# A mixture-of-experts layer gets a separate table for its first eight blocks, from the counts of half of the tokens

## The edit

Blocks 0 to 7 get their own table (`first_*`), made between the choosing of groups 1 and 2 from `half`, the block counts of the first two groups; the main table then has only the other 39 blocks, and four classes of blocks where it had five. ScalarE reads the first table before the last group's rows are copied. TensorE no longer waits for the main table before the first four pairs. The order of the weights' splitting (`weights_hi`, `weights_lo`) and of `split_biases` changes with it, and the warm-up products ahead of the experts fall from 20 to 6.

```diff
+    CLASSES = 4
+    BOUNDS = 5
+    LATER = NB - EARLY
+    PAIRS_EARLY = EARLY // 2
-    WARM_START, WARM_W, WARM_RANKS, WARM_SIZE, WARM_TABLE, WARM_EXPERTS = 11, 4, 8, 8, 8, 20
+    WARM_START, WARM_W, WARM_RANKS, WARM_SIZE, WARM_TABLE, WARM_EXPERTS = 11, 4, 10, 8, 8, 6
...
# ScalarE
+            gelu(3, 1)
+            act_e.preload_act_table(ACT.Sigmoid)
+            act_e.wait_ge(s_first_table, 1)
+            rows = table_values(mybir.EngineType.Activation, table[0:1, 0, :], 0, EARLY, XROWS - P)
+            rows_landed = act_e.value_load(wait_early[0:1, 0:1], min_val=1, max_val=2)
+            rows_by_token(3)
...
-            act_e.wait_ge(s_table, 1)
-            rows = table_values(mybir.EngineType.Activation, table[0:1, 0, :], 0, EARLY, XROWS - P)
             for g in range(NG // 2):
                 act_e.wait_ge(s_disp[g], 16 * TOPK * GT)
             act_e.wait_ge(s_rows, rows_landed)
...
# TensorE
+            def first_places():
+                pe.wait_ge(s_first_size, 1)
+                nc.tensor.matmul(first_pre_ps, before[:, :], first_size, start=True, stop=True)
...
+            def first_table():
+                pe.wait_ge(s_lg, NG - 1)
+                pe.wait_ge(s_first_own, 1)
+                nc.tensor.matmul(first_row_ps, ones_f[:, :], first_row[:, :], start=True, stop=True)
+                nc.tensor.matmul(first_exp_ps, expert, first_owner[:, :], start=True, stop=True)
...
             for g in range(NG):
+                if g == NG - 1:
+                    pe.wait_ge(s_first_table, 1)
                 logits(g)
...
+                if g == NG - 2:
+                    first_table()
...
+            load_owners(0, EARLY)
             warm_up(WARM_RANKS, bank[3])
...
-            pe.wait_ge(s_table, 1)
             warm_up(WARM_EXPERTS, bank[3])
             transpose_y(0)
             pe.wait_ge(s_gub, 32)
-            pe.wait_ge(s_blk_e, 1)
...
             for p in range(PAIRS):
+                if p == PAIRS_EARLY:
+                    pe.wait_ge(s_table, 1)
+                    pe.wait_ge(s_blk_e, 1)
                 if p + 1 < PAIRS:
                     transpose_y(p + 1)
...
# VectorE
             weights_lo(2, 3)
+            split_biases()
             choose(1)
             place(1)
...
-            split_biases()
+            after(nc.vector.tensor_tensor(first_pieces[:, :, :], first_parts[:, :, :],
+                                          half[:, :].unsqueeze(1).broadcast_to([V, 2, 2]), ALU.mult))
...
             weights_lo(4)
+            dve.wait_ge(s_first_pre, 1)
...
             choose(2)
             weights_lo(5)
+            dve.wait_ge(s_first_ps, 1)
+            nc.vector.tensor_scalar(table[0:1, 0, 0:EARLY], first_row_ps, float(DUMMY), None, ALU.add).then_inc(s_rows, 1)
...
+            nc.vector.tensor_copy(table[0:1, 1, 0:EARLY], first_exp_ps).then_inc(s_first_table, 1)
             place(2)
...
             weights_lo(6)
+            weights_lo(7)
             choose(3)
...
-            weights_lo(7, 8)
-            weights_lo(*range(9, CHUNKS))
...
             y_lo(0)
+            weights_lo(8)
             for p in range(PAIRS):
...
+                if p <= 1:
+                    weights_lo(9 + p)
                 activate(p)
+                if p == 0:
+                    weights_lo(11)
```

More of the change, by code:

```diff
@@ L116, in adaln_moe_ffn @@
         upto = sb("upto", [V, PARTS_READ])
-        parts = sb("parts", [V, 2, CLASSES])
-        vcol = sb("vcol", [V, 4])
-        expert, row0, vtmp, vtmp2 = (vcol[:, n:n + 1] for n in range(4))
+        parts = sb("parts", [V, 2, BOUNDS])
+        first_parts = sb("first_parts", [V, 2, 2])
+        vcol = sb("vcol", [V, 3])
+        expert, row0, vtmp = (vcol[:, n:n + 1] for n in range(3))
         pad = sb("pad", [P // PAD_ROWS, PAD_ROWS, RW])
@@ L145, in adaln_moe_ffn @@
         half = sb("half", [V, 2])
-        bounds = sb("bounds", [V, CLASSES])
-        early, soon, to_half, to_most, all_blocks = (bounds[:, n:n + 1] for n in range(CLASSES))
+        bounds = sb("bounds", [V, BOUNDS])
+        early, soon, to_half, to_most, all_blocks = (bounds[:, n:n + 1] for n in range(BOUNDS))
         room_left = sb("room_left", [V, 1])
         fillable = sb("fillable", [V, 1])
-        pieces = sb("pieces", [V, 2, CLASSES])
+        pieces = sb("pieces", [V, 2, BOUNDS])
+        first_pieces = sb("first_pieces", [V, 2, 2])
+        first = sb("first", [V, 6])
+        first_size, first_low, first_from, first_to, first_base, first_taken = (first[:, n:n + 1] for n in range(6))
+        first_started = sb("first_started", [V, EARLY])
+        first_owner = sb("first_owner", [V, EARLY])
+        first_row = sb("first_row", [V, EARLY])
         size_low = sb("size_low", [V, 2])
@@ L232, in adaln_moe_ffn @@
         s_rows = sem("s_rows")
-        s_blocks = sem("s_blocks")
+        s_first_size = sem("s_first_size")
+        s_first_pre = sem("s_first_pre")
+        s_first_own = sem("s_first_own")
+        s_first_ps = sem("s_first_ps")
+        s_first_table = sem("s_first_table")
         s_fill = sem("s_fill")
@@ L272, in adaln_moe_ffn @@
         cnt_ps = bank[5][0:V, 64:64 + NG - 1]
-        before_ps = bank[5][0:V, 72:73]
+        first_pre_ps = bank[5][0:V, 72:73]
+        first_full_ps = bank[5][0:1, 76:77]
+        first_row_ps = bank[4][0:1, 96:96 + EARLY]
+        first_exp_ps = bank[4][0:1, 104:104 + EARLY]
+        first_blk_e_ps = bank[4][:, 112:112 + EARLY]
+        first_bias_ps = bank[4][:, 120:120 + EARLY]
+        first_taken_ps = bank[4][0:V, 128:129]
         cap_ps = bank[0][0:V, 0:1]
-        early_ps = bank[0][0:1, 4:6]
+        soon_ps = bank[4][0:1, 132:133]
         pre_ps = bank[4][0:V, 64:65]
         ends_ps = bank[4][0:1, 72:72 + E]
[L278 to L282, removed]
+        row_ps = bank[5][0:1, 96:96 + LATER]
+        exp_ps = bank[5][0:1, 152:152 + LATER]
+        has_ps = bank[5][0:1, 208:208 + PARTS_READ * 2 * (PAIRS - PAIRS_EARLY)].rearrange("p (n b) -> p n b", n=PARTS_READ)
+        blk_e_ps = bank[5][:, 360:360 + LATER]
+        bias_of_ps = bank[5][:, 416:416 + LATER]
         ygT_ps = [bank[i][:, :].rearrange("p (j c s) -> p j c s", j=2, c=HC) for i in range(2)]
@@ L472, in _ @@
             nc.gpsimd.tensor_tensor(vtmp, late[:, 1:2], late[:, 2:3], ALU.add).then_inc(s_const, 1)
[L473 to L478, removed]
+            pool.wait_ge(s_const, 28)
@@ L485, in _ @@
+            nc.gpsimd.tensor_scalar(first_parts[:, 1, 0:1], of_class[:, 1:2], 1.0, None, ALU.mult).then_inc(s_const, 1)
+            nc.gpsimd.tensor_tensor(vtmp, vtmp, late[:, 3:4], ALU.add).then_inc(s_const, 1)
+            pool.wait_ge(s_const, 36)
             nc.gpsimd.tensor_scalar(vtmp, vtmp, float(-E), None, ALU.mult).then_inc(s_const, 1)
-            pool.wait_ge(s_const, 35)
+            pool.wait_ge(s_const, 37)
             nc.gpsimd.tensor_tensor(expert, expert, vtmp, ALU.add).then_inc(s_const, 1)
-            pool.wait_ge(s_const, 36)
+            pool.wait_ge(s_const, 38)
@@ L566, in _ @@
             act_e.wait_ge(s_cbias, 1)
[L567 to L582, removed]
+            gelu(0, 0)
+            gelu(0, 1)
+            weights_hi(1)
+            weights_hi(2)
+            rows_by_token(0)
+            weights_hi(3)
+            gelu(1, 0)
+            weights_hi(4)
+            gelu(1, 1)
+            copy_xT(2)
+            weights_hi(5)
+            rows_by_token(1)
+            weights_hi(6)
+            weights_hi(7)
+            gelu(2, 0)
+            weights_hi(8)
+            gelu(2, 1)
+            copy_xT(3)
+            weights_hi(9)
+            rows_by_token(2)
+            weights_hi(10)
+            gelu(3, 0)
+            weights_hi(11)
+            gelu(3, 1)
[4 more added lines that the diff above has]
+            rows_by_token(3)
             act_e.wait_ge(s_ldif, 1)
@@ L793, in _, with load_owners @@
                         transpose_x(g + 2)
+                    if g == NG - 3:
+                        first_places()
+            owners = {}
+            def load_owners(lo, hi):
+                for r, value in enumerate(table_values(mybir.EngineType.PE, table[0:1, 1, :], lo, hi - lo, E - 1), lo):
+                    owners[r] = value
+            load_owners(0, EARLY)
             warm_up(WARM_RANKS, bank[3])
@@ L799, in _ @@
             nc.tensor.matmul(pre_ps, before[:, :], size, start=True, stop=True)
-            nc.tensor.matmul(early_ps, of_class[:, 0:1], bounds[:, 0:2], start=True, stop=True)
+            nc.tensor.matmul(soon_ps, of_class[:, 0:1], soon, start=True, stop=True)
             nc.tensor.matmul(ends_ps, cnt[:, NG - 2:NG - 1], ident[0:V, 0:E], start=True, stop=True).then_inc(s_pre, 1)
@@ L806, in _ @@
             for n in range(PARTS_READ):
-                nc.tensor.matmul(has_ps[:, n, 0:NB], upto[:, n:n + 1], owner[:, :], start=True, stop=True)
+                nc.tensor.matmul(has_ps[:, n, 0:LATER], upto[:, n:n + 1], owner[:, :], start=True, stop=True)
```

(76 more changed lines are left out.)

54 lines of the change are left out of this document (28 added, 26 removed).

## The program it belongs to

```python
y      = gelu(x @ W.T + fc_bias + lowrank(x) / (H * R) + cond)     # per batch
logits = y @ router_weight                                         # T x 16
topk_w, topk_i = top_k(logits, 2);  topk_w = softmax(topk_w)
gu     = einsum('th,ehf->tef', y, gate_up) + gate_up_bias          # 256 -> 256
gate, up = minimum(gu[..., ::2], 7), clip(gu[..., 1::2], -7, 7)
act    = (up + 1) * gate * sigmoid(1.702 * gate)
out    = sum over the two experts of topk_w * (act @ down[e] + down_bias[e])
return x + out
```

## Baseline

| | before |
|---|---|
| time, median (range) | 157.05 us (156.06 to 157.44) |
| profiled execution: time, span | 157.04 us, 154.6 us |
| TensorE busy | 127.6 us, 83% |
| VectorE, ScalarE, GpSimd busy | 95.6, 70.8, 97.8 us |

### Profiler output for the unedited kernel

How to read it: one execution, slowest core, us unless ns; L and a number is a source line. 1 busy time by engine, 2 the same in 40 slices (tenths; PEclk the granted TensorE clock), 3 DMA queues, 4 the chain that set the end, 5 groups by cost and what they waited for, 6 DMA issues and landing times.

```text
span 154.6 us, 3303 instructions
## 1 busy us (share of the span) xinstructions
PE 127.6 (83%) x950; PEld 113.3 (73%) x950; DVE 95.6 (62%) x290; ACT 70.8 (46%) x136; POOL 97.8 (63%) x136
## 2 busy tenths in 40 slices
PE   5999998997998113999999999899999999985100
PEld 5766575764987103999999999899989999984000
DVE  0153759889678930476656556555655669995870
ACT  3336678687480010344465464456546445543000
POOL 7874647787777987740775566556556665675720
PEclk9999999999789955699999999999999999999555
DMA  3999999942222999892797462624521696782771
GB/s 82 300 331 345 348 348 355 365 154 88 88 103 103 297 291 278 248 322 78 208 303 233 149 183 98 209 70 140 152 91 33 181 380 257 221 284 71 230 246 68
DMA packets 26272, 32.18 MB, mean 208 GB/s; under 512 B 5002, under 2 KB 21614, under 8 KB 26256
## 3 DMA queue, kind: packets, MB, share of 16 engines
q1 hardware_dynamic: 19136, 20.40, 43.9%
q0 software_dynamic: 3792, 8.43, 15.2%
q10 hardware_dynamic: 3328, 3.15, 6.3%
HBM read 19.14 MB, written 14.73 MB: 219 GB/s over the span
## 4 chain that ended last, share of the span: by engine, by line
PE 63%; DVE 12%; issue 8%; DMA 7%; POOL 3%; ACTq 2%; ACT 1%; DVEq 0%; POOLq 0%
PE bank L831 20%; PE bank L852 9%; PE bank L818 7%; PE bank L711 6%; PE bank L721 4%; PE bank L826 3%; PE bank L848 3%; PE bank L840 3%; POOL pair_results L523 3%; DMA yrow<-pair_results 3%; DMA yg<-dispatched 3%; PE bank L659 2%; DVE x_sb L1087 2%; DMA pair_results<-res,idx 2%; PE bank L700 2%
## 5 line engine op out<-in xcount | busy, mean ns | idle before, releaser
L523 POOL DMA_INDIRECT pair_results<-res,idx x47 | 46.7, 993 | 32.9 <-issue 13.5
L508 POOL DMA_INDIRECT dispatched<-yrow,slot x32 | 37.7, 1177 | 12.7 <-issue 8.8
L605 ACT ACTIVATE ygT_hi<-bank 128x512 fp32r<-128x512 f32 (+1 forms) x24 | 14.2, 590 | 35.5 <-PE bank L818 35.4
L1052 DVE TENSOR_TENSOR ygT_lo<-bank,ygT_hi 128x512 fp32r<-128x512 f32 (+1 forms) x24 | 16.3, 678 | 18.3 <-ACT ygT_hi L605 18.3
L831 PE MATMUL bank<-wgu_hi,ygT_hi 128*128 x94 | 26.9, 286 | 0.0
L831 PE MATMUL bank<-wgu_hi,ygT_lo 128*128 x94 | 26.9, 286 | 0.0
L831 PE MATMUL bank<-wgu_raw,ygT_hi 128*128 x94 | 26.9, 286 | 0.0
L818 PE MATMUL bank<-ident,yg 128*128 128x128 f32 x94 | 15.2, 286 | 9.7 <-issue 6.5
L818 PEld LDWEIGHTS bank<-ident,yg 128*128 128x128 f32 x94 | 11.1, 146 | 11.1 <-issue 7.6
L831 PEld LDWEIGHTS bank<-wgu_hi,ygT_hi 128*128 128x128 f32 x94 | 18.4, 195 | 0.0
L831 PEld LDWEIGHTS bank<-wgu_raw,ygT_hi 128*128 128x128 f32 x94 | 18.3, 194 | 0.0
(11 more groups left out here) (171 smaller groups left out, 255.7 us busy)
## 6 DMA issues: line engine op xcount, KB each, us to landing
yg<-dispatched SPq DMA_DIRECT2D x39, 129.0 KB, 3.3
wgu_raw<-in_L_ffn_gate_up_proj SPq DMA_DIRECT2D x8, 512.0 KB, 7.4
yrow<-pair_results SPq DMA_DIRECT2D x6, 512.0 KB, 5.2
dispatched<-pad SPq DMA_DIRECT2D x17, 129.0 KB, 10.7
x_sb<-in_x SPq DMA_DIRECT2D x4, 512.0 KB, 7.1
wd_raw<-in_L_ffn_down_proj SPq DMA_DIRECT2D x4, 512.0 KB, 11.2
out<-x_sb ACTq DMA_DIRECT2D x8, 256.0 KB
yg<-dispatched ACTq DMA_DIRECT2D x8, 129.0 KB, 3.9
```

The lines of the kernel that those rows point to most:

```text
L508: nc.gpsimd.indirect_dma_start(out=xs, out_offset=bass.IndirectOffsetOnAxis(ap=slot[:, t, k:k + 1], axis=0), in_=yrow[:, t, :], in_offset= ...
L523: nc.gpsimd.indirect_dma_start(out=rs, out_offset=bass.IndirectOffsetOnAxis(ap=idx[:, n:n + 1], axis=0), in_=res[:, n % RES, :], in_offset ...
L605: nc.scalar.activation(ygT["hi"][:, b, 0:n], ygT_ps[b][:, 0:n], ACT.Copy).then_inc(s_yhi, 1)
L1052: nc.vector.tensor_tensor(ygT["lo"][:, b, 0:n], ygT_ps[b][:, 0:n], ygT["hi"][:, b, 0:n].bitcast(FP32), ALU.subtract).then_inc(s_ylo, 1)
```

## Expected

TensorE, close to full from 60.42 to about 131 us, sets the end by when it gets going. Of 2.8 us won at pair 4, the restart takes up to 1.7, leaving 1.1 to 2.8, taken as 1.9: 155.2 us, range 152.0 to 158.5.

## Measured

Slower: a run takes 1.6% more time than it did.

The changed kernel takes 159.61 us (median of 10 runs, 158.01 to 162.82) against 156.74 us before in the same runs: a ratio of 1.0157 with a 95% interval of 1.0101 to 1.0213. It is slower, by 2.5 us after the ratio (0.0157 x 156.74). All ratios here leave out the slow runs, those more than 1.5% above the fastest of their kernel, and the profiled executions of four of the experiments were such runs, so that traces are compared by distances within them and not by their times. The profiled execution took 159.21 us, its span is 157.3 us against 154.6. Both profiled executions reach the first choosing of experts at the same time (16.2 us), so their times can be compared directly.

The account below looks back on a forecast made before the run.

Parts of the forecast that it names:

- the second pair would be transposed some 8 us sooner: TensorE, start of experts: group 1 lands by 48.7 us, first data about 51.5, second pair near 52.5 instead of 60.42.
- a wait for blocks 8 and 9: TensorE ahead of pair 4: it comes there near 61.5 us and waits some 6 us for blocks loaded behind 16 pads.
- The step that failed: SyncE loads blocks 8 and 9 from 63.35 us; landing takes about 3.87, so pair 4 is there at about 67.2.
- a table 1 us later would be made up by freer DMA engines: Main table: perhaps 1 us later from added VectorE work, an estimate; early loads leave DMA engines freer, taken to cancel it.
- The cost of the restart: TensorE after the wait at pair 4: low clock costs 1.7 us more, out of 2.8 us won there.
- The stated way to a slower time: Last group's choosing 3 us late, blocks 8 and 9 at 70.2, cold restart, about 159.1 us; slower by over 1%: 0.18.

## Looking back

### Why the prediction was wrong

It said 155.2 us, 1.9 us faster than before; measured were 159.6, about 2.5 us slower by the ratio of 1.0157 (1.0101 to 1.0213).

The main cause: the loads of the second eight blocks (8 to 15) began 4.73 us later than before (68.08 against 63.35 us), though the first eight came sooner. They stand in SyncE's program order behind 16 pad writes, and the pads wait for the main table, which holds the other 39 blocks. With the early blocks done by 62.4 us, TensorE stood 8.39 us for blocks 8 and 9, started them 0.93 us later than before (70.79 against 69.86 us), and then ran mostly at the low clock (granted mean 0.66 from 70.8 to 75.9 us), which made the next step, from one pair's transposes to the next pair's, 1.58 us longer (4.92 against 3.34 us). These two add up to the 2.51 us by which the following pair was late, and that is the loss. With only the loads put ahead of the pads the wait at blocks 8 and 9 was gone, but 5.01 us of idle time came back one pair later, and four runs from 155.37 to 160.22 us left the time open. With TensorE's register read for those blocks also moved out of the time in which the pads are written, the changed kernel took 156.42 us (ratio 0.9985, 0.9931 to 1.0038), as much as before; the loss was gone. That shows what the changed kernel waits for; that the same wait, later and longer, is what makes it slower than the kernel before is read from the two traces.

Point by point:

- That the second pair would be transposed some 8 us sooner was right in number, and partly by luck: its transposes were done by 52.07 us where they started at 60.42 before, against 52.5 forecast. The forecast had the loads wait until 48.7 us for group 1's rows, after the 5.2 us between the same scatter of group 2 and the loads behind it. But the pads stood in those 5.2 us: with the pads moved behind these loads they began 2.94 to 3.62 us after that scatter, in three runs. The early loads went out at 45.64 us, 2.01 us behind the scatter's last issue (43.63). TensorE came to them only at 51.02, straight from the main table's products and the warm-up, without a wait. And 5.61 us of the late start before were not put to the loads at all: they stand where TensorE reads the experts of eight blocks into registers during the pad writes, and 1.60 us were left with the pads moved away.
- That most of it would be spent in a wait for blocks 8 and 9 was right in mechanism: 8.39 us, where 6 were forecast. With the early loads held back until the main table was there, the second pair came 6 us later and the sixth only 0.76 us later in the trace, counted from the first choosing; two of the four runs of that kernel took over 164 us, so their times do not settle it.
- The step that failed: that the loads of blocks 8 and 9 would start at 63.35 us as before, since a table 1 us later would be made up by freer DMA engines. They started at 68.08. Blocks 8 and 9 were in use 2.71 us after that, not 3.87, so TensorE used them at 70.79 and not at the 67.2 forecast: 3.6 of the 4.4 us by which the forecast was off. The table was 2.57 us later (50.61 against 48.04), and the pads took 2.00 us more (12.96 against 10.96), so nothing was made up. Before, one scatter instruction of GpSimd took 5.50 us, where most take 0.96, while the pads went out: it ended 0.83 us behind a row of five weight splits of VectorE (`weights_lo`, 49.02 to 54.76 us). The change spreads those splits over the first pairs, and GpSimd scattered all along beside the pads. From 52.5 to 62.2 us the DMA engines were busy for 0.90 of the time and moved 261 GB/s, where before they had been busy for 0.96 and moved 294: they were not freer in a way that helped. The Trainium skill, page "DMA: Bandwidth & Descriptors", section "Queues, rings and completion order", says that each DMA engine takes the queues it has work for in turn, packet by packet; the pads' times agree with that: where they were written behind the scatter, in the kernel before with the pads moved behind the loads of blocks 8 to 15, they took 9.68 us, and in the two runs of the changed kernel with the pads behind those loads, which met only the end of the scatter, 10.69 and 11.49. That the steady scatter is what lengthened them is read from these traces; no run was made for it.
- What made the table late is read from the traces too: of the 2.57 us, 1.25 were there when group 1 was chosen (25.42 against 24.17), behind the split of the biases (VectorE, 24.11 to 25.42 us) that had been moved ahead of it, and 2.34 when the last group was chosen (42.16 against 39.82), with the products for the first table (0.92 us of TensorE, 34.29 to 35.21) in between. With that split moved into an idle stretch of VectorE the table came only 0.67 us sooner and the time did not change (ratio 1.0137, 1.0023 to 1.0251); in that trace the low clock fell on another part of the ranking (0.60 from 34 to 38 us, where it had been 1.00). How much of the loss the later table causes, and how much the longer pads, stays open.
- The cost of the restart was right, 1.7 us forecast and 1.58 measured, but the forecast counted only about half of it (it took 1.9 us out of 1.1 to 2.8). With TensorE kept busy through the wait by 70 transposes that do no needed work the step took 3.70 us instead of 4.92, and the kernel 158.44 us (ratio 1.0109, 1.0059 to 1.0158), which overlaps that of the changed kernel.
- The stated way to a slower time, the last choosing 3 us late, blocks 8 and 9 at 70.2 us, a restart at the low clock, and 159.1 us, is in the main what happened: 2.34 us, 70.79 us and 159.6 us. It left out the longer pads (2.00 us) and the shorter way from load to use (1.16 us less), which partly cancel. It was held to be the less likely case, because the added work on VectorE and TensorE ahead of the table was put at 1 us without being added up.

The change is not without worth. The kernel before with the same two edits (loads ahead of pads, register read moved) took 160.22 us (ratio 1.0181, 1.0113 to 1.0249), so behind these edits the change brings 1.9%. How much of it is the early table and how much the new order of the weight splits is open: in that run the five splits still stood in a row, one instruction of group 2's scatter took 5.59 us beside them, and the loads of blocks 8 on, which there follow the scatter, came 3.15 us later. What the edits do not remove is the next gate: in the changed kernel with them TensorE waited 4.80 us for blocks 16 and 17, which are behind the pads for good reason, since the last blocks of each expert hold pad rows.

### What to carry to other kernels

Work that is started sooner ends sooner only up to the next piece that is still on its old schedule: before moving a start forward, look up what issues the input of the piece after it, and what stands ahead of that in the issuing engine's order. A wait in mid-stream costs twice where TensorE's clock falls, 8.39 us of idle time and then 1.58 us on full work. Steps added to a chain in which VectorE and TensorE take turns are to be summed up row by row, since each is short and many of them are on the chain.

### What was not expected of the hardware

- TensorE's read of eight experts from SBUF into registers took part in a stall of 5.01 us when it came while pads were being written; with the loads still ahead of the pads and the read moved to a time before them, the same pair followed the one ahead of it by 3.28 us in the midst of the pads. Later reads, with no pads about, left gaps of 0.15 to 0.60 us. In the kernel before, 5.61 us of idle time ahead of the second pair stand at the same kind of read, and 1.60 us were left with the pads moved behind. What slows the read is not shown.
- GpSimd's scatter instructions mostly take 0.96 us, and of the 33 that took over 1.3 us in the eight traces 32 ended 0.82 to 0.85 us after a weight split of VectorE. Beside one split they took up to 1.97 us, beside two in a row 2.74 to 3.24, and beside five in a row 5.50 us in the kernel before and 5.59 in the same kernel with the pads moved away from that time, so the pads are not the cause. Not every scatter that runs beside a split is long: one in the changed kernel (52.78 us) took 0.96 us though a split began 0.11 us behind its start. No run was made in which only the splits were moved.
- In seven of the eight traces the granted clock falls toward its lower level once in the ranking, at a place that differs by some 8 us between them (mean 0.60 in 34 to 38 us of one, 0.70 in 42 to 46 us of another); in the eighth, with the loads ahead of the pads and the register read moved, it stays at 1.00 until 52 us. In the run with the split of the biases moved it stands beside a gain of 1.30 us that shrank to 0.67 on the way to the table.
